# Gated cross-attention and memory block: 160 instead of 192 key columns for each entry, with the 32 keys of the middle tile held twice

**Trace summary.** How to read it: one execution, slowest core, us unless ns; L and a number is a source line. 1 busy time by engine, 2 the same in 40 slices (tenths; PEclk the granted TensorE clock), 3 DMA queues, 4 the chain that set the end, 5 groups by cost and what they waited for, 6 DMA issues and landing times.

```text
span 1353.1 us, 19525 instructions
## 1 busy us (share of the span) xinstructions
PE 1291.6 (95%) x6815; PEld 1116.2 (82%) x6815; DVE 718.8 (53%) x1457; ACT 562.5 (42%) x1156; POOL 206.7 (15%) x283
## 2 busy tenths in 40 slices
PE   2799999999999999999999999989999999999985
PEld 2689889889889988988998898868888887788864
DVE  6655555555555555555555555552222375564566
ACT  3354444445444444444444444451112143353433
POOL 0112112112111211211221121100000024003022
PEclk9899999999999999999999999989999999999988
DMA  8253454445345345434534544665555567566623
GB/s 256 68 145 113 118 166 123 115 143 142 107 135 158 113 117 161 128 107 145 148 108 126 163 117 117 211 204 201 200 189 187 174 230 282 183 242 214 236 74 127
DMA packets 195823, 212.94 MB, mean 157 GB/s; under 512 B 14595, under 2 KB 146693, under 8 KB 195589
## 3 DMA queue, kind: packets, MB, share of 16 engines
q1 hardware_dynamic: 195716, 211.61, 49.6%
HBM read 173.82 MB, written 37.75 MB: 156 GB/s over the span
## 4 chain that ended last, share of the span: by engine, by line
PE 93%; DVE 4%; issue 1%; ACT 1%; DMA 1%; DVEq 0%; POOL 0%; SPq 0%
PE proj_ps L2175 25%; PE turn_ps L1826 10%; PE proj_ps L1826 10%; PE turn_ps L2312 10%; PE score_ps L2312 9%; PE score_ps L1817 6%; PE head_ps L2231 4%; PE proj_ps L2312 3%; PE turn_ps L1812 2%; PE out_ps L2231 2%; PE score_ps L1812 2%; PE proj_ps L2354 2%; PE out_ps L2312 2%; PE head_ps L2312 2%; PE proj_ps L2290 1%; PE head_ps L2344 1%
## 5 line engine op out<-in xcount | busy, mean ns | idle before, releaser
L929 POOL TENSOR_TENSOR bias_n<-bias_n,hide_n 128x192 f32<-128x192 f32 x256 | 155.2, 628 | 706.1 <-DMA bias_n<-in_fside_Bx32xSxS_dram 654.3
L1015 DVE TENSOR_TENSOR wo_n<-wo_in,wo_n 128x1024 fp32r<-128x1024 f32 x96 | 126.7, 1321 | 217.8 <-ACT wo_n L2635 217.2
L2635 ACT ACTIVATE wo_n<-wo_in 128x1024 fp32r<-128x1024 f32 x96 | 101.7, 1059 | 253.5 <-PE out_ps L2312 139.6
L2175 PE MATMUL proj_ps<-xnT_p,wq 128*128 128x512 f32 x768 | 181.4, 392 | 1.4 <-DVE xnT_p L1015 1.4
L1826 PE MATMUL turn_ps<-ctxT_n,wv 128*128 128x384 f32 x768 | 182.2, 346 | 0.0
L2175 PE MATMUL proj_ps<-xnT_p,wq_odd 128*128 128x512 f32 x768 | 181.3, 392 | 0.0
L2175 PEld LDWEIGHTS proj_ps<-xnT_p,wq 128*128 128x128 f32 x768 | 143.0, 188 | 31.3 <-DVE xnT_p L1015 1.8
L2175 PEld LDWEIGHTS proj_ps<-xnT_p,wq_odd 128*128 128x128 f32 x768 | 143.0, 188 | 29.6
L1380 DVE CUSTOM_DVE_ANT_0 probs_n<-score_ps,bias_n 128x192 f32<-128x192 f32 x256 | 88.7, 355 | 133.1 <-PE score_ps L1817 65.8
L2911 ACT ACTIVATE probs_n<-probs_n,row 128x192 f32<-128x192 f32 x256 | 116.3, 455 | 99.2 <-DVE row L1380 99.2
L2312 PE MATMUL turn_ps<-wo_n,oT_in 128*128 128x512 f32 x576 | 149.0, 394 | 0.0
(11 more groups left out here) (230 smaller groups left out, 1584.8 us busy)
## 6 DMA issues: line engine op xcount, KB each, us to landing
wo_in<-in_L_xattn_Wo_dram SPq DMA_DIRECT2D x96, 512.0 KB, 3.8
oT_dram<-oT_n SPq DMA_DIRECT2D x64, 512.0 KB, 3.3
bias_n<-in_fside_Bx32xSxS_dram SPq DMA_DIRECT2D x256, 96.0 KB, 2.2
raw<-in_L_xattn_Wk_dram SPq DMA_DIRECT2D x32, 512.0 KB, 4.6
raw<-in_L_xattn_Wq_dram SPq DMA_DIRECT2D x32, 512.0 KB, 5.2
raw_v<-in_L_xattn_Wv_dram SPq DMA_DIRECT2D x32, 512.0 KB, 4.1
oT_in<-oT_dram SPq DMA_DIRECT2D x32, 512.0 KB, 3.9
oT_in<-oT_dram SPq DMA_DIRECT2D x64, 256.0 KB, 2.7
```

The costliest lines, as they stand in the source:

```text
L929: nc.gpsimd.tensor_tensor(bias_n[:, n, :], bias_n[:, n, :], hide_n[:, n, :], ALU.add).then_inc(bias_masked, 1)
L1015: return V.tensor_tensor(dst, src, hi.bitcast(F32), ALU.subtract)
L2175: return pe.matmul(dst[:, 0:cols.stop - cols.start], weights[:, a, c * DH:(c + 1) * DH], src[:, b, c, cols], start=(n == 0), stop=(n == 3 ...
L2635: return A.activation(dst, src, ACT.Copy, scale=scale)
```

**Starting point.**

| what | value |
|---|---|
| median of 3 runs | 1354.0 us (1353.22 to 1355.87) |
| the profiled execution's own time | 1354.89 us |
| its span in the profile | 1353.1 us |
| busy: TensorE (PE), its weight loads (PEld) | 1291.6 us (95%), 1116.2 us (82%) |
| busy: VectorE (DVE), ScalarE (ACT), GpSimd (POOL) | 718.8 us (53%), 562.5 us (42%), 206.7 us (15%) |
| chain of waits, by engine | PE 93%, DVE 4%, ACT 1%, issue 1%, DMA 1% |
| key projections (PE, 128x384, x768) | 139.3 us busy |
| value projections (PE, 128x384, x768) | 182.2 us busy |
| scores (PE, 128x192, x768) | 121.9 us busy |

**Computes.**

```python
q = (layernorm(x) @ Wq).reshape(b, 512, 32, 128)
k = (ctx @ Wk).reshape(b, 1024, 32, 128)
v = (ctx @ Wv).reshape(b, 1024, 32, 128)
score = einsum('bqhd,bkhd->bhqk', q, k) * 128 ** -0.5 + position_bias
score = where(mask, score, -inf)
probs = where(mask, softmax(score), 0)
x = x + tanh(g_xattn) * einsum('bhqk,bkhd->bqhd', probs, v).reshape(b, 512, 4096) @ Wo
...   # then a gated feed-forward block with a small memory, which the change does not touch
```

**Patch.** Each entry keeps 160 columns instead of 192, so projections of keys and values have 320 columns and scores 160; the search for the stretch goes in steps of 32 keys instead of 64. The middle tile of probs times values now has 32 keys of each entry, and holds each of them twice: values high in one block of 32 rows, values low in the next, and the probabilities of the 32 keys in both. So the three passes there become two. VectorE writes the doubled probabilities (`probs_mid`) in an operation of their own and turns the copied values of two blocks into their low parts in two more; ScalarE copies the turned values in two operations instead of one. The diff, cut to its core (left out: sizes of the search's buffers, the start groups of the context, which copy 64 instead of 128 columns for the middle tile):

```diff
-    KW = 192
+    KW = 160
     TAIL = KW - P
+    KS = P + 2 * TAIL
+    ENDS, MIDS = (slice(0, P), slice(KW + TAIL, B * KW)), (slice(P, KW), slice(KW, KW + TAIL))
     HALF = S // 2
     SWEEP_TILES = ((0, 1, 2, 3), (4, 5), (6, 7))
-    TK = B * KW
+    TC = B * KW
+    TK = B * KS
     TT = TK // P
-    GRAIN = 64
+    GRAIN = 32
...
-    ctxT_n = at("ctxT_n", part(C, 0, 24), [P, 2, NC, TK], F32R)
+    ctxT_n = at("ctxT_n", part(C, 0, 24), [P, 2, NC, TC], F32R)
     hide_n = at("hide_n", part(HIDE, 4, 3), [P, T, KW], BF16)
-    kT_n = at("kT_n", part(KQ_K, 0, 3), [P, 2, TK], F32R)
+    kT_n = at("kT_n", part(KQ_K, 0, 3), [P, 2, TC], F32R)
     v_n = at("v_n", part(VV, 0, 3), [P, 2, TT, DH], F32R)
     bias_n = at("bias_n", (VV[0] + 3 * KB, 6 * KB), [P, T, KW])
-    probs_n = at("probs_n", part(BIAS, 1, 6), [P, QT, TK])
+    probs_n = at("probs_n", part(BIAS, 1, 6), [P, QT, TC])
+    probs_mid = at("probs_mid", part(C, 20, 4), [P, QT, B, 2, TAIL])
...
-            return probs_n[:, qt, n * P:(n + 1) * P]
+            return probs_n[:, qt, ENDS[n // 2]] if n != 1 else probs_mid[:, qt, :, :, :].rearrange("p b r k -> p (b r k)")
...
-                load_ctx(1, TAIL, P - TAIL, 1, 0)
-                load_ctx(2, 0, P, 1, P - TAIL)
+                load_ctx(1, TAIL, TAIL, 1, 0)
+                load_ctx(2, 0, P, 1, TAIL)
...
-                        ins = less(kT_n[:, LO, :], proj_ps[0][:, 0:TK], kT_n[:, HI, :])
+                        ins = less(kT_n[:, LO, :], proj_ps[0][:, 0:TC], kT_n[:, HI, :])
...
-                    p_b = probs_n[:, :, b * KW:(b + 1) * KW]
-                    V.tensor_tensor(p_b, p_b, recip_p[:, own].unsqueeze(2).to_broadcast((P, QT, KW)), ALU.mult).then_inc(norm_done, 1)
+                    p_b, shares = probs_n[:, :, ENDS[b]], recip_p[:, own].unsqueeze(2)
+                    V.tensor_tensor(probs_mid[:, :, b, :, :], probs_n[:, :, MIDS[b]].unsqueeze(2).to_broadcast((P, QT, 2, TAIL)),
+                                    shares.unsqueeze(3).to_broadcast((P, QT, 2, TAIL)), ALU.mult)
+                    V.tensor_tensor(p_b, p_b, shares.to_broadcast((P, QT, P)), ALU.mult).then_inc(norm_done, 1)
 
                 def v_all(g):
                     dve.wait_ge(v_hi, g + 1)
-                    less(v_n[:, LO, :, :].rearrange("p t d -> p (t d)"), V_TURNED[:, 0:TK],
-                         v_n[:, HI, :, :].rearrange("p t d -> p (t d)")).then_inc(v_lo, 1)
+                    for b in range(B):
+                        low = slice((2 * b + 1) * TAIL, (2 * b + 2) * TAIL)
+                        less(v_n[low, HI, 1, :], V_TURNED[low, P:2 * P], v_n[low, HI, 1, :])
+                    turned_v = V_TURNED[:, 0:TK].rearrange("p (t d) -> p t d", d=DH)
+                    less(v_n[:, LO, 0:TT:2, :], turned_v[:, 0:TT:2, :], v_n[:, HI, 0:TT:2, :]).then_inc(v_lo, 1)
...
-                        mm = project(proj_ps[0], "k", ctxT_n, slice(0, TK), n)
+                        mm = project(proj_ps[0], "k", ctxT_n, slice(0, TC), n)
...
-                        mm = project(turn_ps[0], "v", ctxT_n, slice(0, TK), n)
+                        mm = project(turn_ps[0], "v", ctxT_n, slice(0, TC), n)
...
-                    for a, h in PASSES:
-                        for b, rows in (((0, slice(0, P)),), ((0, slice(0, TAIL)), (1, slice(TAIL, P))), ((1, slice(0, P)),))[n]:
+                    passes = ((HI, HI), (HI, LO)) if n == 1 else PASSES
+                    for a, h in passes:
+                        for b, rows in (((0, slice(0, P)),), ((0, slice(0, KS - P)), (1, slice(KS - P, P))), ((1, slice(0, P)),))[n]:
                             mm = pe.matmul(PV_BANKS[b][:, :], v_n[rows, a, n, :], pT_n[rows, n, h, :],
-                                           start=(n == b and (a, h) == PASSES[0]), stop=(n == b + 1 and (a, h) == PASSES[-1]))
+                                           start=(n == b and (a, h) == passes[0]), stop=(n == b + 1 and (a, h) == passes[-1]))
                     mm.then_inc(pv_done, 1)
...
-                        ins = copy(kT_n[:, HI, :], proj_ps[0][:, 0:TK])
+                        ins = copy(kT_n[:, HI, :], proj_ps[0][:, 0:TC])
...
-                    copy(vT[:, 0:TK], turn_ps[0][:, 0:TK]).then_inc(vT_sb, 1)
+                    copy(vT[:, P:2 * P].rearrange("p (b r k) -> p b r k", b=B, k=TAIL),
+                         turn_ps[0][:, P:P + B * TAIL].rearrange("p (b k) -> p b k", k=TAIL).unsqueeze(2).to_broadcast((P, B, 2, TAIL)))
+                    copy(vT[:, 0:2 * P * B].rearrange("p (b n) -> p b n", b=B)[:, :, 0:P],
+                         turn_ps[0][:, 0:B * (KW + TAIL)].rearrange("p (b n) -> p b n", b=B)[:, :, 0:P]).then_inc(vT_sb, 1)
```

More of the change, by code:

```diff
@@ L198, in program @@
     (STD, R0, V1, V2, V3, RSTD, VAR1, LOGVAR, NORM, SIG, U, GATE, COEF, TOTAL) = range(14)
-    seen = at("seen", place(0.125), [P, B, NG])
-    grain = at("grain", place(0.125), [P, 2, NG])
-    found = at("found", place(0.4375), [P, 112])
+    seen = at("seen", place(0.25), [P, B, NG])
+    grain = at("grain", place(0.25), [P, 2, NG])
+    found = at("found", place(0.8125), [P, 208])
     seen_grain, start_at, end_at = (found[:, n * B * NG:(n + 1) * B * NG] for n in range(3))
@@ L286, in start_dst_n, with start_src_n @@
             t, c = (k % 8) // 2 if k < 8 else (k - 8) // 2 if k < 14 else QT + (k - 14) // 2, 4 * (k % 2)
-            return (ctxT_n if 8 <= k < 14 else xnT_p)[:, :, c:c + 4, t * P:(t + 1) * P]
+            if 8 <= k < 14:
+                return ctxT_n[:, :, c:c + 4, CTX_COLS[t]]
+            return xnT_p[:, :, c:c + 4, t * P:(t + 1) * P]
+        CTX_COLS = (slice(0, P), slice(P, P + 2 * TAIL), slice(TC - P, TC))
+        def start_src_n(k):
+            return START_PAIRED[k % 4].rearrange("p (c n) -> p c n", n=P)[:, :, 0:2 * TAIL if k in (10, 11) else P]
         ACC = [turn_ps[0], turn_ps[1], score_half[0], score_half[1]]
@@ L1365, in start_group @@
                     dst = start_dst_n(k)
-                    less(dst[:, LO], START_PAIRED[k % 4].rearrange("p (c n) -> p c n", n=P), dst[:, HI]).then_inc(start_lo, 1)
+                    less(dst[:, LO], start_src_n(k), dst[:, HI]).then_inc(start_lo, 1)
                 def normal(t):
@@ L1809, in _, with turn_blocks @@
         def _(pe):
-            def turn_blocks(dst, blocks):
+            def turn_blocks(dst, blocks, rows=P):
                 for n, blk in enumerate(blocks):
-                    last = pe.transpose(dst[:, n * P:(n + 1) * P], blk, ident[:])
+                    last = pe.transpose(dst[:, n * P:n * P + rows], blk, ident[0:rows, 0:rows])
                 return last
@@ L2191, in start_group @@
                         pe.wait_ge(ctx_load[j], DMA * (2 if j == 1 else 1))
-                        src = stage_p[j // 2][:, j % 2, :]
+                        src = stage_p[j // 2][0:2 * TAIL if j == 1 else P, j % 2, :]
                     else:
@@ L2197, in start_group @@
                     c = 4 * (k % 2)
-                    turn_blocks(START_PAIRED[k % 4], [src[:, (c + n) * P:(c + n + 1) * P] for n in range(4)]).then_inc(start_ps, 1)
+                    turn_blocks(START_PAIRED[k % 4], [src[:, (c + n) * P:(c + n + 1) * P] for n in range(4)],
+                                2 * TAIL if k in (10, 11) else P).then_inc(start_ps, 1)
                 def scores(g, t, first):
@@ L2898, in start_group @@
                     act.wait_ge(start_ps, k + 1)
-                    copy(start_dst_n(k)[:, HI], START_PAIRED[k % 4].rearrange("p (c n) -> p c n", n=P)).then_inc(start_hi, 1)
+                    copy(start_dst_n(k)[:, HI], start_src_n(k)).then_inc(start_hi, 1)
                 def out_n(g, b):
```

**Effect.** Change in run time: -3.4%.

The changed kernel took 1308.4 us (1306.3 to 1311.4), the kernel before 1354.9 us in the runs compared with it; the ratio is 0.9656 with a 95% interval of 0.963 to 0.9682. So 46.5 us are gone, where 51 were forecast from 1354.0, with 1308.4 inside the range of 1293 to 1311.

The account below looks back on a forecast made before the run. TensorE was taken as the bound, 93% of the chain of waits. Savings of 1.28 and 0.23 us a head, 48 us over 32 heads, gave 1306, or 1296 with cheaper scores; predicted 1303 us, 1293 to 1311 in 8 cases of 10.

Parts of the forecast that it names:

- 1.28 us a head: Key and value projections: 64 columns fewer take 26.7 ns from each of 24 key and 24 value products per head.
- one pair of passes in the middle tile: Probs times values, middle tile: one of three paired passes goes, saving 0.23 us a head.
- The scores: 24 score products a head: floor from the weight load expected, little gain; if paid by columns, 13.3 ns each, another 10 us.
- the sum: Key and value columns plus the dropped pass: 1.51 us a head, 48 us over 32 heads, giving 1306 us.
- VectorE stays off the path: Before the transposes: 0.95 us of gap stays, so half a microsecond of new work does not hold TensorE; slower 0.02.

**Why the prediction was right, and where a term was off.**

**The main cause.** The change pays by 64 columns fewer in each key and value product of the 32 heads. With only these 64 columns put back, the 30 heads between the first and the last took 775.6 us instead of 735.2, which is 40.4 of the 47.1 us that these heads lost against the kernel before (782.3); the whole time rose from 1306.7 to 1347.8 us. Both stages were bound by the columns that TensorE streams: the 24 key products went from 4.18 to 3.52 us, 174 to 147 ns each, 0.43 ns for each column taken away, at a granted clock of 1.00 (2.4 GHz). The prediction had 1.28 us a head here; the stages show 0.66 + 0.66 = 1.32, and the 30 heads 1.35.

**The pass that goes.** The prediction took 0.23 us a head for one pair of passes in the middle tile. The stage went from 2.47 to 2.23 us, and with a third pass put back it took 2.47 again, and the 30 heads 741.9 us instead of 735.2: 0.22 us a head, 7 us in 32 heads, as forecast. The whole time was then only 4.4 us above the changed kernel's second measurement (1311.2 against 1306.7), taken on another chip; two executions of one kernel differ by about as much as is missing. The two costs, 40.4 and 6.7 us, add up to the 47.1 us of the 30 heads.

**The scores.** The prediction gave the 24 score products of a head two prices: nothing, if a product costs no less than the load of its weights (the sum is then 1306), or a saving of another 10 us, if it is paid by its columns (1296). It leaned to the first and put its number between them, at 1303. (In the trace each product is a load of weight columns, LDWEIGHTS, and a MATMUL that streams the columns of the other operand.) The runs show the first price alone: 192 columns instead of 160 left the score stage at 6.19 against 6.20 us, and half the weight columns took it to 5.58 us (501.38 to 506.96) with the 160 columns untouched. This was the term that the prediction sized wrongly: some 3 us of its number stood for a saving that does not exist. The plain sum of 1306 is nearer to the measured 1308.4 and to the 1306.7 of the second measurement.

The row that told it ahead of the change was that of 32 products with 64 columns each, one every 110 ns. In the changed kernel it stands the same (ns min/median/max, first to last start), beside weight loads of 48 and 64 columns:

```profile
L1834 PE MATMUL out_ps<-wvdT,avT x32: 217/275/275, 1049.3 to 1052.7; 128*128 128x64 f32 x32
...
L1834 PEld LDWEIGHTS head_ps<-keysT,wrT x2: 116/118/119, 1036.8 to 1036.9; 64*48 64x48 f32 x2
...
L1834 PEld LDWEIGHTS head_ps<-rkT,wr_in x2: 129/131/133, 1043.1 to 1043.1; 48*64 48x64 f32 x2
```

3.4 us for 31 steps is 110 ns. With 128 rows, a load of 64 columns took 134 ns (the median in the run with half the weight columns) and one of 128 columns 188: 54 ns for 64 columns, 0.84 ns each. The rows made little difference: 64 columns took 131 ns with 48 rows and 134 with 128. The Trainium skill, "TensorE: Matmul & The Clock Gate", section "LDWEIGHTS (loading the stationary operand)", puts a load at its columns divided by 1.2 in ns, whatever the rows; by that an estimate for 128 columns is 107 ns. The trace of this case agrees in the 0.84 ns for each further column and in the 100 to 110 ns from one short product to the next; the 188 ns that one load shows are longer than that. With 64 weight columns a score product came every 73 ns, near the 69 ns that 160 columns take at the 0.43 ns measured above: it was then paid by what streams.

**VectorE stays off the path.** The prediction had the end of the shares (VectorE's product of the probabilities and the reciprocals of their sums) 1.59 us ahead of the transposes, 0.95 of it left with the shorter key stage, and half a microsecond of new work at most. The outcome was right: TensorE is busy in all of the 735.20 us of the 30 heads. Two readings were not. The delay came to more: in the head shown, the shares ended 2.59 us after the key stage began in the kernel before (521.91 to 519.32), and 3.22 us after it in the changed one (521.43 to 518.21), 0.63 us later. And the gap was measured to the transposes of the values, which do not need the shares. To those of the middle tile, the first that need all of them, it was 2.36 us before and is 1.06 now. In another head of the changed kernel it was 0.61 (399.34 to 399.95). With the key stage some 0.6 to 1.1 us shorter still, an estimate from these two heads, VectorE would begin to hold the transposes up.

**What the sum does not hold.** The stretch of the heads fell by 49.0 to 50.7 us, more than the 48 forecast; the 1.7 us between the two values lie in the first head, where the granted clock was 1.00 from 72 to 76 us in one execution and 0.54 to 0.61 in the other. The first profile gave 3.2 us back ahead of the heads: there 24 query products took 8.35 us (60.33 to 68.68), at a granted clock of 0.50 (1.2 GHz) for most of the way. A second execution of the same kernel reached the first score product 2.8 us earlier, at a clock of 0.81 from 60 to 65 us, so nearly all of this is no cost of the change. That 1308.4 came out so near to the sum of 1306 is thus in part luck: a larger saving in the heads and a late start partly cancel.

**What stays open.** Why the clock comes back at different times in executions of one program was not tried. The wider bias, exponential and search of the kernel before were not put back alone; with them light and the projections wide, 0.7% was left (ratio 0.9934), 8.8 us. In the 30 heads 6.7 us were left (782.3 against 775.6), and the pass in the middle tile accounts for all of them. That a short product waits for the load of its weights, and not for the writing of its 128 rows, is argued from the loads' times and not shown.

**What to carry to other kernels.**

Before paying for fewer columns in a product, look at two steps: that of the product itself and that of a short product with the same number of weight columns. Where the first is the longer, its columns are paid for one by one (27 ns for 64 at a granted clock of 1.00 here), down to the second; columns below that are free, so narrowing a 192-column product with 128 weight columns gave nothing, while narrowing a 384-column one gave all of it. Where the work that fills a wait is shortened, follow the slower chain beside it, up to the product that needs its result: here the distance from VectorE's shares to the first transposes that need all of them fell from 2.36 to 1.06 us, while the transposes that come next in the timeline need none of them.

**What the runs showed of the hardware.**

- A product of TensorE with 128 float32 weight columns did not come more often than about every 100 to 110 ns, whether 64, 160 or 192 columns streamed (3.4 us for 31 steps; 0.30 and 0.31 us for three); with 64 weight columns and 160 streaming ones it came every 73 ns (0.22 us for three), where 81 were expected.
- The same loads, which show 188 ns each, are hidden where the stream is longer: key products of 320 columns step by 147 ns, those of 384 by 174.
- The granted clock in one stretch (60 to 65 us) was 0.50 in one execution and 0.81 in another of the same program; the 24 query products around it took 8.35 and 6.95 us. In the first head (72 to 76 us) it was 1.00 in the one and 0.54 to 0.61 in the other, and the heads took 767.5 and 769.2 us.
